# A batch's stage chain laid over eight tiles, plans in four parts, padding on SyncE, scatters spread

### Which function is being tuned?

```python
# x: (4, 1024, 128); 16 heads of 8; 8 experts, FF = 512, top 2
h = layernorm(x) * (1 + ca) + sa                       # ca, sa, ... from silu(c) @ wmod, one row per batch
q, k, v = h @ W_q.T, h @ W_k.T, h @ W_v.T              # split into 16 heads
attn = einsum('bihd,bjhd->bhij', q, k) * decay / sqrt(8)   # decay[h,i,j] = gamma[h]**(i-j) for i >= j, else 0
y = einsum('bhij,bjhd->bihd', attn, v)
yn = (y - mean) / sqrt(var + EPS)                      # over a whole sequence and a head: (1, 3) of b i h d
x = x + ga * ((yn * gn_weight + gn_bias) @ W_o.T)
h = layernorm(x) * (1 + cb) + sb
topk_vals, topk_idx = top_k(h @ router_w.T + router_b, 2)
w = softmax(topk_vals)
out = h + sum over the two experts e of a token: w_e * (gelu(h @ w1[e].T + b1[e]) @ w2[e].T + b2[e])
x = x + gb * (layernorm(out) * ln_w + ln_b)
```

### What was edited?

A batch's chain has 8 places in time instead of 12, with several positions inside one tile (`b_first`, `b_middle`, `b_late`, `b_last`), so batches 0 to 2 go through theirs in tiles 8 to 31 and batch 3 in steps 0 to 7. The scatters follow a table: batch 0's and 1's behind tiles 16 to 22 and 24 to 30, batch 2's in steps 0 to 4, batch 3's in steps 8 to 11. A plan is cut into four parts laid at the places in `PLAN_PIECES`; the operations of a plan are the same. The nine padding transfers go from ScalarE's queue to SyncE's, three behind each of the row loads of steps 11 to 13. The ring of results has 16 buffers instead of 8, and GpSimd sends five results back in steps 4 to 7 and the others behind batch 3's scatters. The means of the heads are written to the side bank instead of the projections' bank, and batch 3 uses two banks for its halves. The statistics of the last sum share a buffer with those of the tiles. VectorE does the second half of batch 3's second normalisation, which ScalarE did.

```diff
 STEPS = TOP_K * TOKENS // SLOTS + EXPERTS - 1
-SENT = 8
+SENT = 16
 
...
-SLOTTED = 16
-PLANNED = [(1, 14), (2, 12), (3, 12)]
+
+PLAN_PIECES = {(2, 0): (0, 0, 1), (2, 3): (0, 1, 3), (2, 4): (0, 3, 4),
+               (3, 3): (1, 0, 2), (3, 5): (1, 2, 4),
+               (3, 8): (2, 0, 1), (3, 9): (2, 1, 2), (3, 10): (2, 2, 3), (3, 11): (2, 3, 4)}
+
+IN_TILES = {8: 1, 9: 3, 10: 1, 11: 3, 12: 3, 13: 3, 14: 2}
+SCATTERS = [IN_TILES, IN_TILES, {8: 3, 9: 4, 10: 3, 11: 4, 12: 2}, {8: 4, 9: 4, 10: 4, 11: 4}]
+SLOTTED = 11
+PAD_AT = 11
 LATE = 19
-RETURNS = {1: (0, 1), 2: (1, 2), 3: (2, 3), 8: (3, 5), 9: (5, 7), 10: (7, 9), 11: (9, 11), 16: (11, 16)}
+RETURNS = {4: (0, 1), 5: (1, 2), 6: (2, 3), 7: (3, 5)}
...
-        SIDE = [BB] * (BATCHES - 1) + [SC[3]]
-        MEANS = [GM] * (BATCHES - 1) + [SC[3][:, 0:2]]
+        SIDE = [(BB, BB)] * (BATCHES - 1) + [(SC[3], BB)]
+        MEANS = [BB[:, 0:2]] * (BATCHES - 1) + [SC[3][:, 0:2]]
         HB, ROWB, OUTB = bank[1:5], bank[5][:, 0:SLOTS], bank[6][:, 0:SLOTS]
...
         def phases_a_b(eng, step, stage, early=None):
 
-            for t in range(TPB):
+            for t in range(TILES):
                 step(t, t % 2)
                 if early and t in EARLY_TILES:
                     early(EARLY_TILES.index(t))
-            for t in range(TPB, TILES):
-                step(t, t % 2)
                 if stage:
                     stages(stage, t)
 
...
+            def pad_region(e):
+                if e == 0:
+                    sp.wait_ge(filled_ready, 1)
+                if e < EXPERTS:
+                    end = sp.value_load(FILLED[0:1, e:e + 1], min_val=e * REGION, max_val=e * REGION + TOKENS)
+                    rows = dispatch[bass.ds(end, SLOTS), :]
+                else:
+                    rows = dispatch[EXPERTS * REGION:, :]
+                sp.dma_start(rows.rearrange("(n p) d -> p n d", p=P), padding).then_inc(padded, 16)
+
+            sp.wait_ge(pool_step, 10)
             for i in range(RING):
                 load_weights(i)
             for i in range(STEPS):
                 if i >= RING:
                     load_weights(i)
                 load_rows(i)
+                if 0 <= i - PAD_AT < 3:
+                    for e in range(3 * (i - PAD_AT), 3 * (i - PAD_AT) + 3):
+                        pad_region(e)
...
+            def scatter(b, first, end):
+
+                for m in range(first, end):
+                    n, k = m // TOP_K, m % TOP_K
+                    t, at = b * TPB + n, (b * TOP_K + k) * TPB + n
+                    nc.gpsimd.indirect_dma_start(
+                        dispatch, bass.IndirectOffsetOnAxis(SLOT[:, at:at + 1], 0),
+                        ROWS[k][:, t * ROW:(t + 1) * ROW], None).then_inc(scattered[b], 16)
+
             def b_stage(b, s):
-                if s == 1:
+                if s == 0:
                     rsqrt(gsc[:, 4 * b + 3:4 * b + 4], gsc[:, 4 * b + 2:4 * b + 3])
-                if s == 5:
+                if s == 2:
                     rsqrt_tiles(rstd2, b)
 
                     pool.wait_ge(rstd_ready, BATCHES + 2 * b + 2)
                     at = slice(b * TPB, (b + 1) * TPB)
                     nc.gpsimd.tensor_tensor(mean2[:, at], mean2[:, at], rstd2[:, at], ALU.mult).then_inc(shift2_ready, 1)
-                if s >= 12:
-
-                    if s == 12:
-                        pool.wait_ge(slot_ready, b + 1)
-                        pool.wait_ge(row_ready, 2 * (b + 1))
-                    for n in range((s - 12) * TPB // 4, (s - 11) * TPB // 4):
-                        t = b * TPB + n
-                        for k in range(TOP_K):
-                            at = (b * TOP_K + k) * TPB + n
-                            nc.gpsimd.indirect_dma_start(
-                                dispatch, bass.IndirectOffsetOnAxis(SLOT[:, at:at + 1], 0),
-                                ROWS[k][:, t * ROW:(t + 1) * ROW], None).then_inc(scattered[b], 16)
...
+            def b_middle(b, s):
+                if s == 0:
                     act.wait_ge(gm_ready, b + 1)
                     nc.scalar.activation(gsc[:, 4 * b:4 * b + 2], MEANS[b], ACT.Copy).then_inc(gm_read, 1)
+                if s == 1:
+                    norm_y(2 * b, b)
+
+            def b_late(b, s):
+                if s == 1:
+                    norm_y(2 * b + 1, b)
+                if s == 3:
+                    normalise_x2(b, 0)
+                if s == 4:
+                    h2_back(2 * b, 0)
+
+            def b_last(b, s):
+                if s == 3 and b < BATCHES - 1:
+                    normalise_x2(b, 1)
+                if s in (5, 6):
+                    row_copies(2 * b + s - 5)
...
+            split_w1(0)
+            slot_stages(0, b_middle)
+            rows_high(0)
+            for i in range(STEPS):
+                if i < STEPS - 1:
+                    split_w1(i + 1)
+                gelu(i)
+                slot_stages(i + 1, b_first)
                 if i < STEPS - 1:
                     rows_high(i + 1)
-
-            slot_stages(0, b_last, b_first, b_stage)
-            split_w1(0)
-            rows_high(0)
-            for i in range(STEPS):
-                if i:
-                    slot_stages(i, b_last, b_first, b_stage)
-                if i == 13:
-                    pad_regions()
-                gelu(i)
+                slot_stages(i + 1, b_middle, b_late, b_last)
...
             def b_first(b, s):
-                if s == 1:
+                if s == 2:
+                    attend(b, 1)
+                if s == 5:
+                    h2_transpose(b, 1)
+
+            def b_middle(b, s):
+                if s == 0:
 
                     pe.wait_ge(gmean_ready, b + 1)
-                    pe.wait_ge(qk_ready, min(TPB * (b + 1) + 3, TILES))
-                    pe.wait_ge(v_ready, min(TPB * (b + 1) + 3, TILES))
+                    need(pe, rank_read, b)
                     if b == BATCHES - 1:
                         pe.wait_ge(p_ready, 2 * TILES)
                     mm(MEANS[b], const("head_mean"), gn[:, 2 * b:2 * b + 2], start=True, stop=True, skip_group_check=True)\
                         .then_inc(gm_ready, 1)
 
-            def b_stage(b, s):
...
+            def b_late(b, s):
+                if s == 1:
+                    attend(b, 0)
...
 
-            slot_stages(0, b_first, b_stage)
             pe.wait_ge(YT_ready, TILES)
             pe.wait_ge(s_ready, TILES)
+            slot_stages(0, b_middle)
             transpose_rows(0)
             for i in range(STEPS):
-                if i:
-                    slot_stages(i, b_first, b_stage)
                 first_layer(i)
+                slot_stages(i + 1, b_first)
                 if i < STEPS - 1:
                     transpose_rows(i + 1)
                 second_layer(i)
+                slot_stages(i + 1, b_middle, b_late)
...
+            def b_first(b, s):
+                if s == 0:
+                    head_moments(b)
+                if s == 1:
+                    norm_affine(b)
+                if s == 4:
+                    hidden(b, 0)
+
+            def b_last(b, s):
+                if s == 0:
+                    head_variance(b)
+                if s in (1, 2):
+                    residual(b, s - 1)
+                if s == 4:
+                    hidden(b, 1)
+                if s == 5:
+                    first_choice(b)
+                if s == 6:
+                    second_choice(b)
+                if s == 7:
+                    weights_and_slots(b)
+                if (b, s) in PLAN_PIECES:
+                    n, first, end = PLAN_PIECES[b, s]
+                    for part in range(first, end):
+                        plan(n, part)
...
-            slot_stages(0, b_stage)
+            phases_a_b(dve, step, None, early)
+
+            slot_stages(0, b_first)
             split_w1(0)
+            slot_stages(0, b_last)
             take_rows(0)
             for i in range(STEPS):
-                if i:
-                    slot_stages(i, b_stage)
-                if 0 <= i - LATE < 3 + BATCHES:
-                    last_scales(i - LATE)
+                slot_stages(i + 1, b_first)
                 if i < STEPS - 1:
                     split_w1(i + 1)
                     take_rows(i + 1)
                 take_dest(i)
+                slot_stages(i + 1, b_last)
+                if 0 <= i - LATE < 3 + BATCHES:
+                    last_scales(i - LATE)
...
```

More of the change, by code:

```diff
@@ L354, in load_rows @@
                   .then_inc(in_loaded[i % RING], 16)
+            padding = PADDING[:, :].rearrange("p (n d) -> p n d", d=ROW)
+            def pad_region(e):
[8 more added lines that the diff above has]
+            sp.wait_ge(pool_step, 10)
             for i in range(RING):
@@ L478, in _ @@
                     send_back(i)
-            for i in range(SLOTTED, STEPS):
+            for i in range(max(end for first, end in RETURNS.values()), STEPS):
                 send_back(i)
@@ L601, in _ @@
```

(119 more changed lines are left out.)

99 lines of the change are left out of this document (34 added, 65 removed).

### What did one profiled run look like?

One profiled execution on the slowest core, in us unless ns is written; L12 is line 12 of the kernel. 1 busy time (PEld: TensorE's weight loads), 2 busy tenths in 40 slices (PEclk: granted clock), 3 DMA queues, 4 the chain that ended last, 5 costly groups with the idle time before them and its releaser, 6 DMA issues.

```text
span 439.7 us, 12175 instructions
## 1 busy us (share of the span) xinstructions
PE 368.2 (84%) x4590; PEld 312.4 (71%) x4590; DVE 269.3 (61%) x866; ACT 195.5 (44%) x497; POOL 228.0 (52%) x218
## 2 busy tenths in 40 slices
PE   4699999999999898964697869967899999997900
PEld 2377778878788676843696869957799999983300
DVE  3379865775646558695287743764369855640782
ACT  1333343464323443331475563715476766740252
POOL 2345443252237843585047577477766655551471
PEclk9979999998559679986599695988899999999975
DMA  8500000000001100007256338499787878715933
GB/s 300 127 1 5 2 3 4 2 3 4 1 14 39 32 20 3 27 31 260 50 156 183 92 106 259 117 220 195 209 248 220 237 230 257 226 63 155 228 95 95
DMA packets 40540, 49.72 MB, mean 113 GB/s; under 512 B 4363, under 2 KB 33039, under 8 KB 40354
## 3 DMA queue, kind: packets, MB, share of 16 engines
q1 hardware_dynamic: 33490, 39.27, 31.6%
q0 software_dynamic: 4544, 8.47, 5.8%
q10 hardware_dynamic: 2448, 1.20, 1.7%
HBM read 37.16 MB, written 12.67 MB: 113 GB/s over the span
## 4 chain that ended last, share of the span: by engine, by line
PE 55%; DVE 12%; POOL 11%; DMA 7%; issue 6%; SPq 3%; ACT 3%; ACTq 2%; DVEq 0%; POOLq 0%
PE SCORES L846 14%; POOL dispatch L457 6%; PE SCORES L725 6%; PE SCORES L703 4%; POOL rstd L408 3%; PE SCORES L729 3%; PE SUMS L712 2%; PE SUMS L713 2%; DMA dispatch<-ROWS,SLOT 2%; SPq L328 2%; POOL Qm L428 2%; PE SCORES L823 2%; PE SUMS L687 2%; DMA IN<-dispatch 2%; PE SUMS L835 2%
## 5 line engine op out<-in xcount | busy, mean ns | idle before, releaser
L470 POOL DMA_INDIRECT returned<-RES,DEST x78 | 78.8, 1010 | 47.9 <-DVE RES L1238 31.1
L846 PE MATMUL SCORES<-EW,HID 128*128 128x128 f32 x624 | 85.9, 295 | 3.5 <-ACT HID L632 3.5
L846 PEld LDWEIGHTS SCORES<-EW,HID 128*128 128x128 f32 x624 | 81.6, 208 | 5.0 <-issue 4.2
L428 POOL TENSOR_TENSOR Qm<-QK,CONST 128x640 f32<-128x640 f32 x32 | 50.5, 1578 | 66.3 <-ACT QK L518 66.1
L457 POOL DMA_INDIRECT dispatch<-ROWS,SLOT x64 | 63.5, 993 | 18.4 <-issue 17.5
L974 DVE TENSOR_TENSOR PR<-SCORES,CONST 128x512 f32<-128x512 f32 x64 | 41.1, 685 | 26.4 <-PE SCORES L703 26.1
L408 POOL TENSOR_TENSOR rstd<-var,minus_half 128x8 f32<-128x8 f32 x12 | 21.4, 1780 | 42.8 <-DVE var L897 42.7
L725 PE MATMUL SCORES<-PR,V 64*32 64x64 f32 x2048 | 38.1, 239 | 0.0
L1222 DVE TENSOR_TENSOR ROW_LO<-SCORES,ROW_HI 128x256 fp32r<-128x256 f32 x39 | 16.4, 421 | 34.5 <-ACT ROW_HI L623 33.8
L725 PEld LDWEIGHTS SCORES<-PR,V 64*32 64x32 f32 x2048 | 31.6, 117 | 6.0 <-DVE PR L974 2.5
L1231 DVE TENSOR_TENSOR RES<-SCORES,EW 128x256 f32<-128x256 f32 x39 | 16.5, 423 | 29.6 <-PE SCORES L846 29.6
(11 more groups left out here) (234 smaller groups left out, 880.4 us busy)
## 6 DMA issues: line engine op xcount, KB each, us to landing
EW<-experts SPq DMA_DIRECT2D x39, 578.0 KB
IN<-dispatch SPq DMA_DIRECT2D x39, 130.0 KB
X<-x SPq DMA_DIRECT2D x4, 512.0 KB, 9.6
PR<-returned SPq DMA_DIRECT2D x8, 256.0 KB, 4.4
EW<-returned SPq DMA_DIRECT2D x8, 256.0 KB, 4.8
out<-X SPq DMA_DIRECT2D x8, 256.0 KB, 2.3
returned<-RES,DEST POOLq DMA_INDIRECT x78
CONST<-consts SPq DMA_DIRECT2D x1, 1244.0 KB, 8.3
```

The source lines that it names most:

```text
L428: nc.gpsimd.tensor_tensor(slots(Qm[p][:, :]), QK[p][:, 0:P].unsqueeze(1).broadcast_to((P, HPG + 1, P)), slots(const("queries")), ALU.mult) ...
L470: nc.gpsimd.indirect_dma_start(returned, bass.IndirectOffsetOnAxis(DEST[at][:, n:n + 1], 0), RES[at][:, n * P:(n + 1) * P], None, bounds_c ...
L846: last = mm(OUTB[:, n * P:(n + 1) * P], HID[f][:, n * P:(n + 1) * P], EW[r][:, FF + f * P:FF + (f + 1) * P], start=(f == 0), stop=(f == FC ...
```

### How long did it take before?

| | us |
|---|---|
| median of 3 runs (lowest, highest) | 441.03 (437.07, 444.35) |
| the profiled execution's own time | 441.49 |
| its span in the profile | 439.7 |
| TensorE busy / weight loads | 368.2 / 312.4 |
| VectorE busy | 269.3 |
| GpSimd busy | 228.0 |
| ScalarE busy | 195.5 |
| GpSimd: 64 scatters into `dispatch`, busy | 63.5 |
| GpSimd: 78 transfers of results to `returned`, busy | 78.8 |
| mean granted TensorE clock (1.0 is full speed) | 0.869 |

### What was expected?

The prediction took GpSimd to bound the kernel from 179 to 209 us. Tiles to 205, steps 0 to 7 49, 31 steps 108 and the end 46 gave 408, plus 3 for half clock: 411 us, 395 to 432 in 8 of 10.

### Faster or slower?

Faster: a run takes 5.4% less time than it did.

The changed kernel takes 416.27 us (median; 413.23 to 421.87). Its ratio to the kernel before is 0.9458, with a 95% interval of 0.928 to 0.9637. That ratio goes by the fast executions alone: of the changed kernel the one of 421.87 us is not in it, and of the kernel before not one of 1729.45 us. The profiled execution took 414.2 us, with a span of 412.4 us against 439.7.

The account below looks back on a forecast made before the run.

Parts of the forecast that it names:

- The end of the tiles: End of the tiles put at about 205 us as before, at 5.5 to 6 us a tile.
- 25 and 18 us of VectorE's work for eight tiles: Eight tiles hold a whole batch chain: an estimated 25 us of VectorE beside 18 us of tile work.
- given back: Cost of the denser chain in the tiles: 5.5 to 6 us a tile, with half-clock stretches remaining (108 to 132 us).
- About 25 us were counted as removable at the first seam: Between tiles and steps, where batch 1's scatters share GpSimd's queue with query products: about 25 us removable.
- 10 at the second: Before step 9, where batch 2's scatters leave TensorE idle 4 us in 258 to 264: 10 us removable.
- 17 us were counted for the padding and step 17 together: ScalarE's nine paddings ahead of its Gelu at 288 to 298 us, and step 17's rows: 17 us removable.
- The steps 0 to 7: First eight expert steps, which now carry batch 3's chain: 49 us in all.
- the other 31: Remaining 31 expert steps, at 3.49 us each at full clock, which the change leaves alone: 108 us.
- TensorE's clock was given 3 us in the sum: Allowance of 3 us for steps at half clock, added to 408 us.
- The way to be slower, every tile at 8 us: Cross-engine waits and half clock make 24 tiles 8 us each, ending at 452 us; slower had chance 0.07.
- The ring of 16: Sixteen result buffers let GpSimd, at 2.5 us a step, catch up its deferred returns.

### Why the forecast of 411 us held, and which of its steps did not

**The main cause.** The kernel gained because TensorE waits less for the rows of the expert steps, and because it has fewer matmuls and a higher granted clock in those steps. From the last tile's output to the result of step 16 the changed kernel took 89.8 us, and the kernel before 114.8 and 108.6 us in two traces. TensorE's idle time in it fell from 26.9 and 26.1 to 14.5 us, and its busy time from 88.0 and 82.5 to 75.3. The larger part of the idle time that went is the wait for the steps' rows, which GpSimd scatters and SyncE loads: 13.8 and 11.6 us before, 3.4 after. With the scatters and the returns of results put back to their old places in the changed kernel it was 16.7 us. The lines, of the kernel before (first trace), the changed one and that with the old places: total us, times, longest.

```profile
PE SCORES L823 <- DMA IN<-dispatch: 13.8, 3, 7.2
...
PE SCORES L845 <- DMA IN<-dispatch: 3.4, 2, 2.9
...
PE SCORES L845 <- DMA IN<-dispatch: 16.7, 5, 6.2
```

Two parts of the gain are shown by runs, and both rest on a batch's chain having 8 places instead of 12. The first is where the scatters stand: with all of them and the returns put back, the kernel took 424.0 us instead of 416.27, the seam between tiles and steps (from the last tile's output to the first step's result) went from 8.7 to 16.6 us and steps 1 to 16 from 81.1 to 88.4. With only batches 0 and 1 put back, the seam was also 16.6 us by the trace, but the kernel took 416.22 us. So the whole time shows what the places of batches 2 and 3 and of the returns are worth, 7.8 us, and no gain from the shorter seam. The second part is the laying of the chain itself: alone, with old scatters, padding and ring, it took 427.85 us beside 437.64 before. Most of that is not a shorter wait for rows, which was still 10.3 us there, and TensorE's idle time in steps 1 to 16 did not fall (20.2 us beside 17.7 and 18.1). Its busy time did, from 80.5 and 74.8 to 67.2 us: batch 2's router, choices and slots are out of the steps, some 27 matmuls with 3.7 us of busy time before, and for the rest the granted clock was 0.94 instead of 0.84 and 0.91. What raised the clock was not tried. The two parts are some 17.5 of the 24.8 us between the medians; the rest lies with the padding, the ring and the spread between executions, which no run here divides.

**The end of the tiles was forecast at 205 us, with 5.5 to 6 us a tile.** It came at 198.9 us; tiles 8 to 31 took (198.92 - 59.99) / 24 = 5.79 us each. The traces of the new chain put the end at 194.1 to 202.2 us, the two of the kernel before at 201.6 and 202.4; how much the tiles won cannot be told from that spread. The size held, but the working behind it did not: it was 25 and 18 us of VectorE's work for eight tiles, and VectorE was busy for 98.9 us in tiles 8 to 31, 33.0 for eight. And nothing was given back for the denser chain: these tiles took (202.37 - 58.74) / 24 = 5.98 us each in the kernel before.

**About 25 us were counted as removable at the first seam, 10 at the second.** At the first, measured were 8.0 (16.69 to 8.70 us). The forecast took the whole burst of scatters from 181 us on for a wait. But the last four tiles, in which most of the burst stood, took 24.4 us before, 6.1 each: they were hardly slower than a tile that carries a chain. Only the remainder behind the last tile, the landing and the row load were a wait. At the second, the wait for batch 2's rows before step 9, steps 1 to 8 became 4.7 us shorter (49.58 to 44.90).

**The padding was to go away by moving to SyncE.** This step failed: 17 us were counted for the padding and step 17 together, and steps 9 to 16 became 12.4 us shorter (48.56 to 36.19), or 7.0 against the second trace of the kernel before (43.18). The forecast priced what the padding costs on ScalarE and put its cost on SyncE, which issues the weight loads, at nothing. Nine paddings of about 1.1 us of issue each made three steps, 11 to 13, take 18.1 us instead of some 10.3. With the padding back on ScalarE the steps took only 3.0 us more; with the same padding spread over five steps they took 2.6 us less, and the kernel 410.57 us. The Trainium skill's page DMA: Bandwidth & Descriptors, section Issuing engines are not separate DMA queues, says that starting DMAs on several engines at once saves only the time that the sequencer takes to start them, which is usually small beside the transfer. The trace agrees as far as one issue goes, 1.1 us beside 4.7 us (median) from issue to landing on SyncE; but nine in a row held ScalarE for 9.9 us, which was not small for steps of 3.4 us.

**The steps 0 to 7 were put at 49 us and the other 31 at 3.49 us, 108 us.** From the last tile's output to step 7's result it took 50.2 us (198.92 to 249.08). The other 31 took 116.4 us, 8 us more, nearly all of it in the padding. The tiles that ended 6 us early made up for it. That these two errors cancel is luck, as nothing in the forecast ties one to the other; the sum came out closer than its terms.

**TensorE's clock was given 3 us in the sum.** It was much larger. From 20 us to step 16's result, the granted clock gives, as 2 x (1 - clock) x length over the three stretches, 99.8 us of the lower of its two levels (1.2 instead of 2.4 GHz) before and 45.1 us after. Of the 27.3 us of span, 18.2 are TensorE's busy time, in the same 4590 matmuls, and only 9.1 are idle time. Part of that belongs to the one execution: the second trace of the kernel before had 9.9 us less busy time than the first, 358.3 instead of 368.2. In the changed kernel all five falls of the clock from 30 us to step 38 stand behind a pause of 1.6 to 2.9 us, so a wait that goes can take half-clock matmuls behind it along: the seam ran at 0.54 to 0.59 in the five traces with batch 1's scatters late, and at 0.64, 0.65 and 0.80 in the three with them early. The Trainium skill's page TensorE: Matmul & The Clock Gate, section HAM oscillation — how this bites in real kernels, prices the throttled time at one half; by that the 54.7 us would be an estimated 27 us. The trace bears out the direction with 18.2 us; in a part of that time the engine had nothing to do anyway.

**The way to be slower, every tile at 8 us,** did not come, although one tile of the changed kernel took 12.4 us.

The ring of 16 was forecast to let GpSimd catch up with its returns. In the changed kernel's trace TensorE waits for no return before the final sum, and what the ring is worth by itself was not tried.

### What carries over to other kernels?

A burst in a queue is worth only what stands behind it when its consumer is free: count the gap of the bounding engine, not the length of the burst. When work moves to an engine that "only" issues transfers, price its issues against the loads that it already feeds per step, and spread them so that each step's loads still leave in a step's time. Where stages of two batches share a queue that works in order, look for a stage that waits in the middle of the other batch's burst.

### What did the runs show of the hardware?

A VectorE operation beside one of GpSimd. In tile 20 of the changed kernel a product of 128x512 from two buffers in SBUF takes 2.35 us, eight of which have a median of 0.69; it ends 0.56 us after GpSimd's query product does. The timelines of both engines, first of the changed kernel, then of the one with the scatters at the old places, where GpSimd started 1.3 us ahead of the product, which took 0.79 us and ends 0.55 us after GpSimd's:

```profile
126.86 2.35 DVE L1088 TENSOR_TENSOR hn<-hn,MOD 128x512 f32<-128x512 f32 x1
...
127.10 1.55 POOL L449 TENSOR_TENSOR Qm<-QK,CONST 128x640 f32<-128x640 f32 x1
```

```profile
125.71 1.56 POOL L449 TENSOR_TENSOR Qm<-QK,CONST 128x640 f32<-128x640 f32 x1 [2.23 <-ACT QK L542]
...
127.03 0.79 DVE L1088 TENSOR_TENSOR hn<-hn,MOD 128x512 f32<-128x512 f32 x1
```

All three kernels with the scatters spread in the tiles show such an operation of 2.35 us, and none of the three with the new chain and the old places; in the kernel before the longest took 1.45 and 2.16 us in its two traces. TensorE paused for 1.6 us behind it in the changed kernel and ran at half clock from 131 to 152 us. The Trainium skill's page SBUF — State Buffer, section SBUF: two separate sides, says that VectorE operations with two SBUF inputs and GpSimd's reads of SBUF exclude each other for a whole instruction. The trace agrees, with 2.35 against 0.69 us and both products ending 0.55 to 0.56 us after GpSimd's. Which of the two comes first cannot be read from the starts: VectorE's record starts 0.24 us ahead of GpSimd's in the first timeline, and GpSimd's product still took 1.55 us, its usual time. That the pause alone brought the long half-clock stretch is not shown: the kernel with only batches 0 and 1 at the old places had no such product and ran at half clock from 133 to 161 us.

The granted clock also fell without a pause: in both traces of the kernel before, at 105.7 and 107.0 us, TensorE had been busy in every half us of the 7 us ahead of it. What lowered it there stays open.
